# Experts and attention of layer 0 joined into one program, with the gate turned between projection tiles

## What was changed

The block's end between experts and attention is gone: each engine's program of attention follows its program of the experts. `WRH` and `WRL` get memory of their own, and head 0's weights are split by ScalarE and VectorE inside the last expert group (`upper_weights` and `lower_weights` of attention are now `upper_head` and `lower_head`, otherwise alike). TensorE projects head 0 right behind the last down product, with the two `turn_gate` calls ahead of tiles 2 and 4. All four copies of the turned gate go to ScalarE; before, VectorE had two. The functions that are only moved are left out here.

```diff
+        WRH = sb0("WRH", [P, 2, KT, QKV], FR)
+        WRL = sb0("WRL", [P, 2, KT, QKV], FR)
...
+        moe.close()
+
+        attention0 = ctx.enter_context(ExitStack())
...
                 load_head(sp, 0, 0)
...
+                load_head(sp, 1, 1)
+                load_sink(0, 0)
...
                 down(GROUPS0 * UN - 1, 1, CH - 1, 1, False)
-                turn_gate(0)
-                turn_gate(1)
...
+                def project(h, p, t):
+                    if t == 0:
+                        pe.wait_ge(w0_split, h + 1)
+                    if isinstance(h, int) and h == 0 and t < 2:
+                        pe.wait_ge(y_gated, KT * t + 1)
+                    ge(pe, biased, T * h + t - 1)
...
+                def step(i, p):
+                    for t in range(T):
+                        if isinstance(i, int) and i == 0 and t in (2, 4):
+                            turn_gate(t // 2 - 1)
...
+                step(0, 0)
+                pe.wait_ge(keys_set, 1)
+                pe.wait_ge(y_copied, 4)
+                step(1, 1)
...
+                def upper_head(h, p):
+                    act.wait_ge(w0_loaded, 32 * h + 32)
+                    ge(act, projected, T * (h - 1))
+                    nc.scalar.activation(WRH[:, p], WR[:], ACT.Copy).then_inc(w0_upper, 1)
...
+                        if q == 2 and last:
+                            upper_head(0, 0)
...
-                for b in (1, 3):
+                for b in range(4):
                     act.wait_ge(y_turned, b + 1)
                     nc.scalar.activation(G[:, 2 * b:2 * b + 2, :],
-                                         PS[:, 4 + b, :].rearrange("p (t n) -> p t n", t=2), ACT.Copy)
+                                         PS[:, 4 + b, :].rearrange("p (t n) -> p t n", t=2), ACT.Copy).then_inc(y_copied, 1)
...
+                def lower_head(h, p):
+                    dve.wait_ge(w0_upper, h + 1)
+                    nc.vector.tensor_tensor(WRL[:, p], WR[:], WRH[:, p].bitcast(F32), ALU.subtract).then_inc(w0_split, 1)
...
+                        if q == 3 and last:
+                            lower_head(0, 0)
...
-                for b in (0, 2):
-                    dve.wait_ge(y_turned, b + 1)
-                    nc.vector.tensor_copy(G[:, 2 * b:2 * b + 2, :],
-                                          PS[:, 4 + b, :].rearrange("p (t n) -> p t n", t=2))
...
+                pool.wait_ge(projected, 1)
                 g.tensor_copy(QK[:, 0:T - 1, P:P + C0],
                               CK[:].unsqueeze(1).to_broadcast([P, T - 1, C0])).then_inc(keys_set, 1)
```

More of the change, by code:

```diff
@@ L499, in build @@
         wn = BIG[:, o:o + 2 * HD0].rearrange("p (a d) -> p a d", a=2)
+        moe.close()
+        attention0 = ctx.enter_context(ExitStack())
+        sba = allocator(attention0)
+        RAW = sba("RAW", [P, 2, T, QKV])
+        ROT = sba("ROT", [P, T, 2 * HD0])
+        QK = sba("QK", [P, T + 2, P + C0 + 1])
+        NRM = sba("NRM", [P, 4, 2, 8])
+        MX = sba("MX", [P, 8, 2])
+        LS = sba("LS", [P, 8, 2])
+        RS = sba("RS", [P, 8, 2])
+        SW = sba("SW", [P, 512])
+        PB = sba("PB", [P, 2, WIDTH0])
@@ new lines, in build @@
+        PT0 = sba("PT0", [P, 2, 3 * P])
+        projected, biased = sem("projected0"), biased0
+        squared, summed, nrm_link, swapped = sem("squared0"), sem("summed0"), sem("norm0_link"), sem("swapped0")
+        sum_link = sem("sum0_link")
+        rope_link, roped, turned, qkt_ready = sem("rope0_link"), sem("roped0"), sem("turned0"), sem("qkt_ready0")
+        keys_set, sink_k_set, sink_v_set = sem("keys0_set"), sem("sink_k_set"), [sem("sink_v_set_even"), sem("sink_v_set_odd")]
+        scored, maxed, expd = sem("scored0"), sem("maxed0"), sem("expd0")
@@ new lines, in build @@
+        recip_link, p_ready, sink_p_ready, p_turned, pt_ready = sem("recip0_link"), sem("p_ready0"), sem("sink_p_ready0"), sem("p_turned0"), sem("pt_ready0")
+        y_copied = sem("moe_y_copied")
+        ctx_done, ctx_copied = sem("ctx_done0"), sem("ctx_copied0")
+        CTXT = BIG[:].rearrange("p (h s) -> p h s", h=H0)
+        KEYS = QK[:, 0:T, :].rearrange("p t n -> p (t n)")
+        LAG_TURN, LAG_SCORES, LAG_NORMALISE, LAG_TURN_P, LAG_VALUES = 3, 4, 5, 6, 7
+        B_PJ, B_QK, B_S, B_PT, B_CTX = 0, 2, 3, 5, 6
@@ new lines, in lagged, with real, score_cols, keys_of @@
+        def lagged(i, t, lag):
+            return (i - 1, t - lag) if t >= lag else (i - 2, t + T - lag)
+        def real(h, n):
+            return not isinstance(h, int) or 0 <= h < n
+        KSTEP = P + C0 + 1
+        SINK_T = T // 2
+        def score_cols(t):
+            return KSTEP + P if t else KSTEP
+        def keys_of(t):
+            lo = (t - 1) * KSTEP if t else 0
+            return KEYS[:, lo:lo + score_cols(t)]
+        def local_scores(t):
+            bank = PS[:, B_S + t % 2, 0:2 * KSTEP].rearrange("p (r c) -> p r c", r=2)
+            return bank[:, 0:2 if t else 1, 0:P]
@@ L500, in build, with sink_scores, local @@
+        def sink_scores(t):
+            return PS[:, B_S + t % 2, P:KSTEP]
+        def local(x, t):
+            return x[:, 0 if t else P:2 * P].rearrange("p (r c) -> p r c", c=P)
         with nc.Block() as block:
@@ L521, in _, with load_sink @@
                 load_head(sp, 0, 0)
+                def load_sink(h, p):
+                    if not isinstance(h, int) or h >= 2:
+                        sp.wait_ge(ctx_done, T * (h - 1))
+                    sp.dma_start(CV[C0:C0 + 1, p, :], din["sink_v"][:, bass.ds(h * HD0, HD0)]
+                                 ).then_inc(sink_v_set[p], 16)
+                load_head(sp, 1, 1)
+                load_sink(0, 0)
+                with sp.Fori(2, H0 - 1, 2) as h:
+                    load_head(sp, h, 0)
+                    load_sink(h - 1, 1)
+                    load_head(sp, h + 1, 1)
+                    load_sink(h, 0)
+                load_sink(H0 - 1, 1)
             @block.tensor
@@ L567, in _ @@
                 down(GROUPS0 * UN - 1, 1, CH - 1, 1, False)
-                turn_gate(0)
-                turn_gate(1)
[L571 to L605, removed]
-                for b in (1, 3):
-                    act.wait_ge(y_turned, b + 1)
-                    nc.scalar.activation(G[:, 2 * b:2 * b + 2, :],
-                                         PS[:, 4 + b, :].rearrange("p (t n) -> p t n", t=2), ACT.Copy)
@@ L644, in _ @@
[L644 to L664, removed]
@@ L696, in build @@
[L696 to L706, removed]
-        def score_cols(t):
-            return KSTEP + P if t else KSTEP
-        def keys_of(t):
-            lo = (t - 1) * KSTEP if t else 0
-            return KEYS[:, lo:lo + score_cols(t)]
-        def local_scores(t):
-            bank = PS[:, B_S + t % 2, 0:2 * KSTEP].rearrange("p (r c) -> p r c", r=2)
-            return bank[:, 0:2 if t else 1, 0:P]
@@ L719, in sink_scores @@
-        def sink_scores(t):
-            return PS[:, B_S + t % 2, P:KSTEP]
-        def local(x, t):
-            return x[:, 0 if t else P:2 * P].rearrange("p (r c) -> p r c", c=P)
-        with nc.Block() as block:
-            @block.sync
-            def _(sp):
-                def load_sink(h, p):
-                    if not isinstance(h, int) or h >= 2:
-                        sp.wait_ge(ctx_done, T * (h - 1))
-                    sp.dma_start(CV[C0:C0 + 1, p, :], din["sink_v"][:, bass.ds(h * HD0, HD0)]
-                                 ).then_inc(sink_v_set[p], 16)
-                load_head(sp, 1, 1)
-                load_sink(0, 0)
-                with sp.Fori(2, H0 - 1, 2) as h:
-                    load_head(sp, h, 0)
-                    load_sink(h - 1, 1)
-                    load_head(sp, h + 1, 1)
-                    load_sink(h, 0)
-                load_sink(H0 - 1, 1)
-            @block.tensor
-            def _(pe):
@@ L816, in _ @@
                 step(H0 + 1, 1)
-            @block.vector
-            def _(dve):
-                v = nc.vector
-                def bias(h, p, t):
-                    if t == 0:
-                        dve.wait_ge(w0_loaded, 32 * h + 32)
-                    ge(dve, ctx_done, T * (h - 2) + min(t + 2, T))
-                    dve.wait_ge(projected, T * h + t + 1)
-                    v.tensor_tensor(RAW[:, p, t, :], PS[:, B_PJ + t % 2, 0:QKV], BR[:, p, :],
-                                    ALU.add).then_inc(biased, 1)
-                def lower_weights(h, p):
-                    dve.wait_ge(w0_upper, h + 1)
-                    v.tensor_tensor(WRL[:, p], WR[:], WRH[:, p].bitcast(F32), ALU.subtract).then_inc(w0_split, 1)
-                def square_sums(h, p, f):
-                    n = 2 * h + f
-                    dve.wait_ge(squared, n + 1)
-                    v.tensor_reduce(NRM[:, 0, f, :], TMP[:].rearrange("p a (t d) -> p a t d", t=4), AX,
-                                    ALU.add).then_inc(sum_link, 1)
-                    dve.wait_ge(sum_link, 2 * n + 1)
```

(231 more changed lines are left out.)

27 lines of the change are left out of this document (removed).

## The program it belongs to

```python
    xn = _layernorm(x, axis=-1)
    s = _L0_attn_ref(xn, ...)                # 1024 tokens, 16 heads of 128
    g = _silu(_L0_ffn_ref(xn, ...))          # 32 experts, top 4
    x = x + s * g
    ...
# _L0_ffn_ref, per expert
            h = jax.nn.silu(x @ gw.T) * (x @ uw.T)
            y = h @ dw.T
            return (acc + w_tok[:, None] * y, None)
# _L0_attn_ref, per head
        q = apply_rope(rmsnorm(q, qn_w), pos)
        lk = apply_rope(rmsnorm(lk, kn_w), pos)
        ls = jnp.einsum('bhsd,bhtd->bhst', q, lk) * scale
        cs = jnp.einsum('bhsd,bcd->bhsc', q, ck) * scale
        merged = 0.5 * (ctx_c + ctx_l)
```

## The kernel as it stood

| what | us |
|---|---|
| time, median of 3 (lowest, highest) | 1414.82 (1412.37, 1415.15) |
| the profiled execution's own time | 1411.05 |
| its span in the trace | 1409.3 |
| TensorE products busy | 1330.0 (94%) |
| VectorE, ScalarE, GpSimd busy | 949.1, 710.5, 511.6 |
| 246.00 to 251.30 us: TensorE products busy | 2.10 of 5.30 |
| 257.00 to 271.00 us: TensorE products busy | 10.35 of 14.00 |
| 340.00 to 580.00 us: TensorE products busy | 239.86 of 240.00 |

### Profiler output for the unedited kernel

The page is one execution under the profiler, slowest core; times in us unless marked ns, Lnnn a source line. Parts: engine busy times, 40 slices in busy tenths (PEclk is TensorE's granted clock), DMA queues, the critical chain, the costliest instruction groups (busy, mean ns, idle before and its releaser), DMA issues. The chain is left out here.

```text
span 1409.3 us, 24942 instructions
## 1 busy us (share of the span) xinstructions
PE 1330.0 (94%) x6515; PEld 1006.0 (71%) x6515; DVE 949.1 (67%) x2578; ACT 710.5 (50%) x1938; POOL 511.6 (36%) x1114
## 2 busy tenths in 40 slices
PE   4899999799999999989979999999999999999999
PEld 4678888699999999968755565656566655656577
DVE  5565555588889898843566768776777768686411
ACT  2334333388888888860134555545454645546410
POOL 2242211477777777720112222232323122231130
PEclk8899999899999999999999999999999999999999
DMA  6653430101010101010000020101010000101000
GB/s 200 153 143 93 117 101 0 45 24 29 23 34 17 34 20 31 0 26 23 4 18 2 15 63 17 34 9 34 16 32 16 17 26 16 33 16 46 16 27 19
DMA packets 48771, 55.93 MB, mean 40 GB/s; under 512 B 17720, under 2 KB 43408, under 8 KB 48688
## 3 DMA queue, kind: packets, MB, share of 16 engines
q1 hardware_dynamic: 48688, 55.04, 13.9%
HBM read 53.45 MB, written 1.31 MB: 39 GB/s over the span
## 5 line engine op out<-in xcount | busy, mean ns | idle before, releaser
L1727 ACT ACTIVATE PT<-PS 128x512 f32<-128x512 f32 (+3 forms) x384 | 185.4, 490 | 251.7 <-PE PS L1253 248.5
L1286 PE MATMUL PS<-PT,V 128*65 128x512 f32 (+3 forms) x768 | 290.0, 486 | 7.2 <-DVE BIG L1555 3.7
L1858 POOL TENSOR_SCALAR_AFFINE_SELECT PT<-PT 128x128 f32<-128x128 f32 x256 | 88.8, 354 | 350.5 <-ACT PT L1727 349.5
L1251 PE MATMUL PS<-QH,KHL 128*128 128x512 f32 (+3 forms) x384 | 198.9, 518 | 0.0
L1505 DVE CUSTOM_DVE_ANT_0 PS<-PS,MASKW 128x128 f32<-128x128 f32 (+3 forms) x256 | 126.0, 496 | 92.5 <-PE PS L1267 70.3
L1286 PEld LDWEIGHTS PS<-PT,V 128*65 128x65 f32 x768 | 98.4, 137 | 94.1 <-issue 45.7
L1267 PE MATMUL PS<-KHL,QH 128*128 128x512 f32 (+3 forms) x384 | 137.7, 360 | 8.8 <-DVE MN L1505 5.8
L1253 PE MATMUL PS<-QL,KH 65*128 65x512 f32 (+3 forms) x384 | 133.4, 348 | 0.0
L1846 POOL TENSOR_TENSOR TMP<-RAW,T 128x160 f32<-128x160 f32 x128 | 67.6, 550 | 162.0 <-DVE RAW L1521 98.0
L750 PE MATMUL PS<-WRH,XH 128*128 128x384 f32 x256 | 115.1, 449 | 5.1 <-DVE WRL L833 2.9
L1509 DVE TENSOR_REDUCE MN<-PS 128x1 f32<-128x512 f32 x128 | 87.5, 684 | 30.6 <-PE PS L1267 30.6
(11 more groups left out here) (239 smaller groups left out, 3219.2 us busy)
## 6 DMA issues: line engine op xcount, KB each, us to landing
WR<-in_w SPq DMA_DIRECT2D x24, 384.0 KB, 3.3
ROWS<-reciprocals SPq DMA_DIRECT2D x32, 256.0 KB, 3.4
BIG<-routing_weights SPq DMA_DIRECT2D x16, 384.0 KB, 5.3
BR<-in_b SPq DMA_DIRECT2D x24, 192.0 KB, 3.1
BIG<-routing_weights SPq DMA_DIRECT2D x16, 256.0 KB, 4.7
BIG<-in_gate_t SPq DMA_DIRECT2D x8, 384.0 KB, 5.7
BIG<-in_up_t SPq DMA_DIRECT2D x8, 384.0 KB, 6.3
BIG<-in_down_t SPq DMA_DIRECT2D x8, 384.0 KB, 6.7
```

What stands on the lines that cost most here:

```text
L1251: nc.tensor.matmul(bank, KHL[:, p, j * P:(j + 1) * P], QH[:, hh, first:first + w], start=True, stop=False)
L1286: ins = nc.tensor.matmul(PS[0:HD1 + 1, B_O, first - half * 512:512], V1[:, p, j, :], PT[:, at:at + w], start=(j == 0), stop=end)
L1727: nc.scalar.activation(PT[:, at:at + w], PS[:, B_ST + c % 3, 0:w], ACT.Exp).then_inc(expd, 1)
L1858: g_.affine_select(out=x, in_=x, pattern=[[1, P]], compare_op=ALU.is_ge, fill=zero, base=0, channel_multiplier=-1).then_inc(kept, 1)
```

## Timing with the edit

The kernel needs nearly the same time, 0.48% less.

The changed kernel takes 1405.33 us (median of 8 runs, 1403.24 to 1408.24) against 1414.55 us of the kernel before, run beside it (1410.37 to 1415.23). The ratio is 0.9952, 95% interval 0.9940 to 0.9964: of 1414.55 us, 6.8 us are gone (5.1 to 8.5). The medians differ by more, 9.2 us; the ratio is what the comparison stands on. Applied to the 1414.82 us that were known before, it gives 1408.0 us.

What follows compares the result with a forecast made beforehand. Bound by the handover between two programs, the fill's end set by the chain from squares to first turn; squares 5.0 us earlier, less 0.4 us for VectorE, leaves 4.6 us: 1410.2 us, range 1407.4 to 1412.8.

Steps and rivals of the forecast that it cites:

- Faster, by 4.6 us: Whole kernel: 5.0 us gained at the squares less 0.4 us, giving 1410.2 us; chance 0.72 of over 0.2% faster.
- The pause of 2.90 us goes: Between experts and attention: TensorE's 2.90 us wait for head 0's split weights vanishes, as they are split during the last expert group.
- The clock stays up: At the first projection: without the pause, full clock, six products of a tile taking about 1.0 us, half of before.
- The turns stay on TensorE: At head 0's projection: both gate turns stay on TensorE, about 1.05 us a lot, with tiles 0 to 3 around them.
- ScalarE's copies and second weights set the squares: Start of squares: ScalarE's copies end at 253.0, second head's weights (0.84 us) at 253.9; squares then, not 258.86, 5.0 us earlier.
- 0.4 us lost to VectorE's order: Ahead of the sums: VectorE now splits the second head's weights and biases tile 4 first, taking 0.4 us off the gain.
- The shift reaches the end unchanged: After the first turn: TensorE is busy nearly all the time, so the chain's shift, 4.6 us, should reach the end.
- The way to slower: ScalarE serves copies and weights late, squares gain nothing, TensorE loses half of 5.70 us at lower clock: 1417.7 us; slower 0.05.

## Looking back

### Why the prediction was right, and where it was off

The main cause of the gain is that TensorE no longer pauses between the experts and attention's first projection, and that its clock does not fall there. That takes both halves of the change: the first head's weights split before the experts end, and the two programs joined. With the split put back behind the experts, in the program that is otherwise as changed, the 2.90 us pause returned and the time was 1413.47 us, 0.9998 of the kernel before (0.9978 to 1.0018). With the early split alone and the block's end kept, 1.53 us of pause remained and the time was 1412.03 us, 0.9993 (0.9974 to 1.0013). The changed kernel has 0.9952 (0.9940 to 0.9964), or 6.8 us less.

- **Faster, by 4.6 us:** right in direction. The ratio gives 1408.0 us on the time known then, inside the range of 1407.4 to 1412.8; the later median of 1405.33 us itself lies 2 us under it. The forecast 1410.2 us was a little high, and 4.6 us is just under the interval of 5.1 to 8.5.
- **The pause of 2.90 us goes, since the weights are split early:** the pause went, but the early split alone does not remove it. With the block's end kept, 1.53 us remained, for the block's end and GpSimd's copy of the keys. Counted from the last down product, the squares start at 13.13 us before, 9.28 with the split alone, and 7.65 as changed; with the program joined but the split late, 12.34. Neither part gives the 5.5 us alone.
- **The clock stays up:** right. The first 5.7 us of projection went from 0.52 of the clock (18 products: nearly all at the lower of the two levels, 1.2 GHz) to 1.00. Extra products that only kept TensorE busy in the old pause brought the squares 2.0 us earlier, with projection itself 0.6 us later: about 2.6 us of the chain were clock in those two profiles. The products at 0.52 of the clock start 0.32 us apart. The Trainium skill, page "TensorE: Matmul & The Clock Gate", Part 1, states that products issued back to back start N divided by 1.2 GHz apart while the array is cold, where N is the number of columns; the estimate from it for 384 columns is 0.32 us, and the trace agrees.
- **The turns stay on TensorE, and where they stand is no gain in itself:** the forecast charged two turns wherever they stood. Both turns ahead of tile 0 left the squares at 7.49 us against 7.65.
- **ScalarE's copies and second weights set the squares, 5.0 us earlier:** the chain was right, the term was 0.5 us short. Squares came 5.5 us earlier, because turns and copies ended 7.0 us behind the last down product instead of the 7.3 us forecast (a turn takes 0.8 us of TensorE from its start to the next, 247.51 to 248.31, not 1.05), and because the sum laid ScalarE's instructions end to end while they overlap by some 0.1 us (the weights start at 252.09, the copies end at 252.21; the squares start at 252.82, the weights end at 252.94). With two copies given to VectorE the squares started at 7.60 us: what binds is the second turn, one copy, and then the 0.85 us of weights, not the number of copies.
- **0.4 us lost to VectorE's order,** because it "now" splits the second head's weights and biases tile 4 ahead of the sums: the size was near, the reason was not. In the kernel before the same two instructions already stood ahead of the sums (the split from 258.75 us, the bias from 259.61, the sums from 260.08). What changed is when they can begin: 0.11 us ahead of the squares before, 0.15 us behind them now, as the split waits for ScalarE's second weights, which end at 252.94. So the sums start 1.49 us behind the squares against 1.22, a loss of 0.3 us. Chain together, at the rope: 5.3 us against the forecast 4.6.
- **The shift reaches the end unchanged:** this step failed in the profile. The last scores came 7.1 us earlier, not 5.3. The rest is mainly a second low stretch of the clock. Before, it lay behind the first turn (0.67 of the clock from 272 to 280 us) and put first and second scores 3.83 us apart; in the profile of the changed kernel they are 2.34 us apart, as the low stretch fell earlier, at 256.45 to 259.95 us, while GpSimd's scaling ahead of the rope was under way, and from squares to rope the only delay is the 0.3 us of the sums. Products that filled the waits of the kernel before made it 2.36 us: 1.5 us for that stretch. But with the same order of work on TensorE and only two copies moved to VectorE, the distance was 3.83 us again and the last scores 5.4 us earlier than before. So about 5.3 us belong to the change; that the other 1.8 us depend on where the low stretch falls in an execution, so that the profile's 7.1 us are partly luck, is the likeliest reading of these profiles and not shown by repeats.
- **The way to slower,** in which ScalarE's queue leaves the squares unmoved and TensorE falls into one more low stretch (1417.7 us), did not come: the squares moved, and the low stretch behind the first turn was there before already.

Open: how often each place of the low stretch occurs in the changed kernel. The intervals of 0.9952, 0.9964 (both turns ahead of the first tile) and 0.9963 (two copies on VectorE) overlap, so time does not tell it. Open too is what the early split alone is worth in time: in its profile the squares came 3.9 us earlier, but the stage from the last scores to layer 1 took 55.1 us, against 52.7 in the kernel before. That stage took 55.1 and 55.2 us also in two of the joined kernels, one of them with the late split, so the split is not shown to lengthen it.

### What to carry to other kernels

At the seam of two programs, prepare the first operand of the second inside the slack of the first, and move every other wait of its first instruction (here the keys' copy) behind work that does not need it: here the early split without the joined program left 1.53 us of pause, and the joined program without the early split left 2.90 us. A pause of TensorE is to be priced with the low clock behind it; here 2.90 us of pause brought about 2.6 us of slow products in one profile, and 1.0 us less in another. When stages upstream vary by microseconds, count places from a common event rather than from the span's start.

### What the runs showed of the hardware that was not expected

The low stretch of the clock varies between executions of the same instructions. Behind the same pause of 2.90 us, the first 5.70 us held 18 products at 0.52 of the clock in the kernel before and 24 at 0.70 in the kernel whose added products come only later; the squares differed by 1.0 us. The Trainium skill, page "TensorE: Matmul & The Clock Gate", Part 1, states that the number of products at the lower clock at a kernel's start varies between runs of one kernel; these traces show the like behind a pause in a kernel's middle. Behind a pause of 1.53 us (early split, block's end kept) the clock held in that profile. In the stage from layer 0's last scores to layer 1's first projection, where the program is the same in all, the eight profiles show 51.0 to 51.1 us at 1.00 of the clock (four), 52.7 at 0.97 (one) and 55.1 to 55.2 at 0.91 (three).
